# One matmul for the four turns of the negated maxima, and squares on ScalarE with pair sums in a ternary feed-forward stage

**Profile.** The page is one execution under the profiler, slowest core; times in us unless marked ns, Lnnn a source line. Parts: engine busy times, 40 slices in busy tenths (PEclk is TensorE's granted clock), DMA queues, the critical chain, the costliest instruction groups (busy, mean ns, idle before and its releaser), DMA issues.

```text
span 1256.1 us, 16191 instructions
## 1 busy us (share of the span) xinstructions
PE 1165.6 (93%) x5418; PEld 885.3 (70%) x5418; DVE 874.8 (70%) x1352; ACT 716.8 (57%) x892; POOL 287.8 (23%) x181
## 2 busy tenths in 40 slices
PE   2899999999999999999999999999997899789856
PEld 2577777777777777777777777777776677467735
DVE  6676766666767676666767666666765788768589
ACT  2455566566556666566555666566565444445664
POOL 5422221332111111112111111112111000245415
PEclk9999999999999999999999999999999799979987
DMA  5000000000000000000000000000000000000001
GB/s 164 20 20 20 3 9 0 0 0 0 0 0 0 0 0 0 0 0 0 0 0 0 0 0 0 0 0 1 1 1 1 1 1 1 1 1 1 1 0 34
DMA packets 9109, 8.73 MB, mean 7 GB/s; under 512 B 3026, under 2 KB 7828, under 8 KB 8980
## 3 DMA queue, kind: packets, MB, share of 16 engines
q1 hardware_dynamic: 4756, 6.40, 1.7%
q10 hardware_dynamic: 4320, 1.90, 0.6%
HBM read 7.25 MB, written 1.05 MB: 7 GB/s over the span
## 4 chain that ended last, share of the span: by engine, by line
PE 81%; DVE 10%; ACT 3%; issue 3%; DMA 1%; POOL 1%; ACTq 0%; DVEq 0%
PE ps L1090 21%; PE ps L1092 21%; PE ps L1091 20%; PE ps L1123 9%; PE ps L1361 2%; PE ps L1245 2%; PE ps L1376 2%; DVE max_part L841 2%; DVE act_lo L973 1%; DMA x_tok<-in_x_dram 1%; PE ps L1130 1%; PE ps L1097 1%; DVE hidden_sq_sum L1059 1%; DVE x_centred L800 1%; ACT x_centred L488 1%
## 5 line engine op out<-in xcount | busy, mean ns | idle before, releaser
L539 ACT ACTIVATE p_hi<-ps 128x1024 fp32r<-128x1024 f32 x256 | 262.9, 1027 | 349.1 <-PE ps L1092 349.1
L841 DVE TENSOR_REDUCE max_part<-ps 128x1 f32<-128x512 f32 x512 | 336.4, 684 | 81.9 <-PE ps L1123 81.4
L417 POOL TENSOR_TENSOR p_lo<-p_full,p_hi 128x1024 fp32r<-128x1024 f32 x64 | 151.9, 2395 | 714.5 <-ACT p_full L545 714.5
L545 ACT ACTIVATE p_full<-ps 128x1024 f32<-128x1024 f32 x256 | 260.6, 1018 | 0.0
L850 DVE TENSOR_TENSOR p_lo<-p_full,p_hi 128x1024 fp32r<-128x1024 f32 x192 | 241.3, 1257 | 27.3 <-ACT p_full L545 27.3
L1123 PE MATMUL ps<-ctxT_hi,q_hi 96*128 96x512 f32 x512 | 204.2, 408 | 6.7 <-DVE max_part L841 5.3
L1090 PE MATMUL ps<-p_hi,ctx_hi 128*97 128x512 f32 x512 | 205.4, 401 | 1.5 <-POOL p_lo L417 0.9
L1090 PE MATMUL ps<-q_hi,ctxT_hi 97*128 97x512 f32 x512 | 206.1, 403 | 0.5 <-DVE threshold L878 0.5
L1092 PE MATMUL ps<-q_hi,ctxT_lo 97*128 97x512 f32 x512 | 203.0, 396 | 0.0
L1091 PE MATMUL ps<-q_lo,ctxT_hi 97*128 97x512 f32 x512 | 202.4, 395 | 0.0
L1092 PE MATMUL ps<-p_hi,ctx_lo 128*97 128x512 f32 x512 | 202.3, 395 | 0.0
(11 more groups left out here) (239 smaller groups left out, 1334.2 us busy)
## 6 DMA issues: line engine op xcount, KB each, us to landing
weight_stage<-in_w_dram SPq DMA_DIRECT2D x3, 576.0 KB, 3.6
x_tok<-in_x_dram ACTq DMA_DIRECT2D x4, 256.0 KB, 12.3
out_dram<-x_tok SPq DMA_DIRECT2D x4, 256.0 KB, 2.3
ctxT<-in_ctxT_dram SPq DMA_DIRECT2D x1, 768.0 KB, 8.7
ctx_k<-in_ctx_dram ACTq DMA_DIRECT2D x1, 768.0 KB, 10.9
wq0T<-in_wq_dram SPq DMA_DIRECT2D x1, 512.0 KB, 3.8
wo<-in_wo_dram SPq DMA_DIRECT2D x1, 512.0 KB, 10.2
wk0T<-in_wk_dram SPq DMA_DIRECT2D x1, 384.0 KB, 5.1
```

The lines of the kernel that those rows point to most:

```text
L417: pool.tensor_tensor(p_lo[:, j % 4, :], p_f[:, j % 2, :], f32(p_hi[:, j % 4, :]), ALU.subtract).then_inc(pl_pool_done, 1)
L539: nc.scalar.activation(p_hi[:, j % 4, :], src, ACT.Exp, scale=SCORE0).then_inc(ph_done, 1)
L545: nc.scalar.activation(p_f[:, j % 2, :], src, ACT.Exp, scale=SCORE0).then_inc(pf_done, 1)
L841: nc.vector.reduce_max(mx_part[:, k // NC, k % NC:k % NC + 1], ps[:, max_bank(k, first), :], axis=AX).then_inc(mx_read, 1)
```

**Timings so far.**

| | before |
|---|---|
| time, median of 3 runs | 1260.25 us (1259.31 to 1260.79) |
| profiled execution | 1257.86 us, span 1256.1 us |
| granted TensorE clock, mean | 0.972 |
| busy: PE, DVE, ACT, POOL | 1165.6, 874.8, 716.8, 287.8 us |
| chain that ended last | PE 81%, DVE 10%, ACT 3%, issue 3% |

**Task.**

```python
# layer 0 attention: x (2048 x 128), context (2048 x 96), 8 heads of 128
sim = q @ k.T * 128 ** -0.5
mean = sim.mean(-1)
attn = softmax((sim - mean) * 1.5 + mean)        # rows of 2048 keys
x = x + concat_heads(attn @ v) @ Wout + bout
# layer 0: mixture of 16 experts; layer 1: attention inside each batch, MLP
...
# layer 1 feed-forward: 128 -> 512 -> 128 features
def ternary_linear(x, w):
    w_t = sign(w) * (abs(w) > 0.5 * mean(abs(w)))
    rms = sqrt(mean(x * x, -1))
    return (x / (rms + 1e-8)) @ w_t.T
x = x + ternary_linear(gelu(ternary_linear(layernorm(x), w_up)), w_down)
```

**Patch.** The four transposes of `neg_max`'s columns become one matmul with all four columns of `neg_max` (now rounded) as weights and the identity, read four times over, as 512 moving columns. It leaves four rows of 512; VectorE, in slot 6, multiplies them by a mask that keeps of row k only its own 128 queries, and writes them as rows 96 to 99 of `q_hi`. ScalarE's copy is gone. The keys get four rows of ones in place of one. GpSimd makes the rounded identity and the mask at the start.

In the ternary stage GpSimd has nothing left. ScalarE squares each unit where it rounded it before; VectorE does the rounding to `act_hi`, and adds the squares of two units in one operation, so 8 additions where 12 were. TensorE sums over the features once a pair, 8 times where it was 4.

```diff
         scratch = sb("scratch", [P, 1])
-        ctxT = sb("ctxT", [C + 1, N])
+        ctxT = sb("ctxT", [C + TC, N])
...
-        ctxT_hi = sba("ctxT_hi", [C + 1, N], F32R)
-        ctxT_lo = sba("ctxT_lo", [C + 1, N], F32R)
+        ctxT_hi = sba("ctxT_hi", [C + TC, N], F32R)
+        ctxT_lo = sba("ctxT_lo", [C + TC, N], F32R)
...
         A_lo = sba("A_lo", [P, H0, C], F32R)
         Bh = sba("B_h", [C + 1, H0, D + 1])
         Acur = sba("A_current", [P, 2, C], F32R)
-        q_hi = sba("q_hi", [C + 1, 2, W], F32R)
-        q_lo = sba("q_lo", [C + 1, 2, W], F32R)
+        q_hi = sba("q_hi", [C + TC, 2, W], F32R)
+        q_lo = sba("q_lo", [C + TC, 2, W], F32R)
         mx_part = sba("max_part", [P, TC, TC])
-        neg_max = sba("neg_max", [P, TC])
+        neg_max = sba("neg_max", [P, TC], F32R)
+        ident_r = sba("ident_rounded", [P, P], F32R)
+        tile_mask = sba("own_query_tile", [TC, W])
         o_sb = sba("o_sb", [C + 1, W])
         rden = sba("recip_den", [P, TC])
         pro = ExitStack()
...
         sb = sb_in(stack)
-        hsq = sb("hidden_sq", [P, 2, W])
+        hsq = sb("hidden_sq", [P, 4, W])
...
             pool.wait_ge(c_ones, 1)
-            pool.memset(ctxT[C:C + 1, :], 1.0).then_inc(c_ones, 1)
+            pool.memset(ctxT[C:C + TC, :], 1.0).then_inc(c_ones, 1)
             pool.wait_ge(c_ones, 2)
-            pool.memset(f32(q_lo[C:C + 1, :, :]), 0.0).then_inc(c_rest, 1)
+            pool.memset(f32(q_lo[C:C + TC, :, :]), 0.0).then_inc(c_rest, 1)
             pool.wait_ge(c_rest, 1)
             pool.memset(eps_ln[:], LN_EPS).then_inc(c_ones, 1)
             link(pool.memset(ident[:], 0.0))
             pool.affine_select(out=ident[:], in_=ident[:], compare_op=ALU.not_equal, fill=1.0, base=0,
                                pattern=[[-1, P]], channel_multiplier=1).then_inc(c_ident, 1)
+            pool.wait_ge(c_ident, 1)
+            pool.tensor_copy(ident_r[:], ident[:]).then_inc(c_ident, 1)
+            link(pool.memset(tile_mask[:], 1.0))
+            link(pool.affine_select(out=tile_mask[:], in_=tile_mask[:], compare_op=ALU.is_ge, fill=0.0, base=0,
+                                    pattern=[[1, W]], channel_multiplier=-P))
+            pool.affine_select(out=tile_mask[:], in_=tile_mask[:], compare_op=ALU.is_ge, fill=0.0, base=P - 1,
+                               pattern=[[-1, W]], channel_multiplier=P).then_inc(c_ident, 1)
             link(pool.memset(Bh[:], 0.0))
...
             o1_low(NC - 2)
             o1_low(NC - 1)
-
-            for u in range(NC * KT):
-                pool.wait_ge(g_done, u + 1)
-                n, m = divmod(u, KT)
-                c = n * (KT - 1) + m - 1
-                if m == 0:
-                    if n >= 2:
-                        pool.wait_ge(ss_done, n - 1)
-                    o = hsum[:, n % 2, :]
-                else:
-                    if c >= 2:
-                        pool.wait_ge(gadd_done, c - 1)
-                    o = hsq[:, c % 2, :]
-                pool.tensor_tensor(o, act_f[:, u % 4, :], act_f[:, u % 4, :], ALU.mult).then_inc(gsq_done, 1)
         @block.scalar
...
                 act.wait_ge(proj_done, n + 1)
                 copy(q_hi[0:C, i % 2, :], ps[0:C, Q_BANK, :]).then_inc(qh_done, 1)
-            def max_row(i, n):
-                act.wait_ge(negT_done, n + 1)
-                copy(q_hi[C:C + 1, i % 2, :], ps[0:1, Q_BANK, :]).then_inc(mrow_done, 1)
-
             def exps(i, j, first=False):
                 g = i * PAIRS + j
...
             copy(ctx_hi[:], ctx_k[:]).then_inc(ctx_hi_done, 1)
             load_function(ACT.Exp)
-            max_row(0, 0)
...
-                        if s == 6 and more:
-                            max_row(qb + 1, i + 1)
...
                 act.wait_ge(u_done, u + 1)
                 if u >= 4:
                     act.wait_ge(gl_done, u - 3)
-                    act.wait_ge(gsq_done, u - 3)
                 nc.scalar.activation(act_f[:, u % 4, :], ps[:, 4 + u % 2, :], ACT.Gelu).then_inc(g_done, 1)
-            def tern_high(u):
+            def tern_square(u):
                 act.wait_ge(g_done, u + 1)
                 if u >= 4:
-                    act.wait_ge(Y2_done, u - 3)
-                copy(act_hi[:, u % 4, :], act_f[:, u % 4, :]).then_inc(gh_done, 1)
+                    act.wait_ge(gadd_done, (u - 4) // 2 + 1)
+                nc.scalar.activation(hsq[:, u % 4, :], act_f[:, u % 4, :], ACT.Square).then_inc(gsq_done, 1)
             def tern_out(n):
                 act.wait_ge(Y2_done, KT * (n + 1))
...
             def tern_rms(n0, n1):
-                act.wait_ge(ss_done, n1)
+                act.wait_ge(ss_done, n1 * KT // 2)
                 i = slice(n0 * TC, n1 * TC)
                 nc.scalar.activation(row_std[:, i], ps[:, 0, i], ACT.Sqrt, scale=1.0 / FF).then_inc(std_done, 1)
             for u in range(NC * KT + 3):
                 if u < NC * KT:
                     gelu(u)
-                    tern_high(u)
+                    tern_square(u)
                 if u == NC * KT:
                     tern_rms(0, NC - 1)
                 if u >= 3 and (u - 3) % KT == KT - 1:
...
+            def max_rows(i, n):
+
+                dve.wait_ge(negT_done, n + 1)
+                nc.vector.tensor_tensor(q_hi[C:C + TC, i % 2, :], ps[0:TC, Q_BANK, :], tile_mask[:],
+                                        ALU.mult).then_inc(mrow_done, 1)
+
...
             max_join(NMX)
             q_low(0, 0)
+            dve.wait_ge(c_ident, 3)
+            max_rows(0, 0)
...
                             if s == len(MX_SLOTS) - 1:
                                 max_join(i * MXI + 2 * NMX)
+                            if s == len(MX_SLOTS):
+                                max_rows(qb + 1, i + 1)
...
-            def add_squares(u):
-                n, m = divmod(u, KT)
-                if m == 0:
-                    return
-                c = n * (KT - 1) + m - 1
-                dve.wait_ge(gsq_done, u + 1)
-                if m > 1:
-                    dve.wait_ge(gadd_done, c)
-                nc.vector.tensor_tensor(hsum[:, n % 2, :], hsum[:, n % 2, :], hsq[:, c % 2, :], ALU.add).then_inc(gadd_done, 1)
+            def tern_high(u):
+
+                dve.wait_ge(g_done, u + 1)
+                if u >= 4:
+                    dve.wait_ge(Y2_done, u - 3)
+                nc.vector.tensor_copy(act_hi[:, u % 4, :], act_f[:, u % 4, :]).then_inc(gh_done, 1)
+
+            def add_pair(v):
+
+                dve.wait_ge(gsq_done, 2 * v + 2)
+                if v >= 2:
+                    dve.wait_ge(ss_done, v - 1)
+                a, b = 2 * v % 4, (2 * v + 1) % 4
+                nc.vector.tensor_tensor(hsum[:, v % 2, :], hsq[:, a, :], hsq[:, b, :], ALU.add).then_inc(gadd_done, 1)
             for u in range(NC * KT + 1):
                 if u < NC * KT:
+                    tern_high(u)
                     low(gh_done, gl_done, u)
-                if u:
-                    add_squares(u - 1)
+                if u and u % 2 == 0:
+                    add_pair(u // 2 - 1)
             def tern_add(n0, n1):
                 dve.wait_ge(std_done, 1 if n0 == 0 else 2)
...
             def turn_max(n):
                 pe.wait_ge(negm_done, n + 1)
                 pe.wait_ge(ql_done, n + 1)
-                for k in range(TC):
-                    last = nc.tensor.transpose(ps[0:1, Q_BANK, k * P:(k + 1) * P], neg_max[:, k:k + 1], ident[:])
-                last.then_inc(negT_done, 1)
+                mm(ps[0:TC, Q_BANK, :].rearrange("t (a q) -> t a q", a=TC), neg_max[:],
+                   ident_r[:].unsqueeze(1).broadcast_to([P, TC, P]), start=True, stop=True).then_inc(negT_done, 1)
...
             last.then_inc(B_done, 1)
+            pe.wait_ge(c_ident, 2)
             turn_max(0)
...
-            def sum_squares(n):
-
-                pe.wait_ge(gadd_done, (KT - 1) * (n + 1))
+            def sum_pair(v):
+
+                n = v // (KT // 2)
+                pe.wait_ge(gadd_done, v + 1)
                 if n == NC - 1:
                     pe.wait_ge(std_done, 1)
                 for k in range(TC):
-                    last = mm(ps[:, 0, n * TC + k:n * TC + k + 1], hsum[:, n % 2, k * P:(k + 1) * P], ones_col[:],
-                              start=n == 0 and k == 0, stop=True, skip_group_check=True)
+                    last = mm(ps[:, 0, n * TC + k:n * TC + k + 1], hsum[:, v % 2, k * P:(k + 1) * P], ones_col[:],
+                              start=v == 0 and k == 0, stop=True, skip_group_check=True)
                 last.then_inc(ss_done, 1)
             def down(u):
...
                     pe.wait_ge(ln_lo, 4 * NC)
-                if u >= 4 and u % KT == KT - 1:
-                    sum_squares(u // KT - 1)
+                if u >= 4 and u % 2 == 0:
+                    sum_pair(u // 2 - 2)
                 if u >= 2 * KT and u % KT == 0:
                     turn_back(Y2_copied, u // KT - 2, u // KT - 1)
             turn_back(Y2_copied, NC - 1, NC)
```

(4 more changed lines are left out.)

**After the run.** New time over old: 0.9916, so faster.

The changed kernel takes 1250.42 us (1249.64 to 1251.97, 4 runs), beside 1260.52 us before in the same comparison: a ratio of 0.9916, 95% interval 0.9892 to 0.994, so some 10 us faster. The two profiled executions lie closer together: a span of 1250.0 us after (time 1251.97, the slowest of its four) against 1256.1 before (1257.86, faster than any other run of before). Their difference, 6.1 us, is what the traces can account for.

What follows compares the result with a forecast made beforehand. The prediction took TensorE to bound the attention loop and VectorE the ternary stage. From 1260.25 us it took off 6.3 for the loop and 3 for the ternary stage, giving 1251.0 us, 8 times in 10 between 1246.5 and 1255.0.

Steps and rivals of the forecast that it cites:

- The loop is bound by TensorE: Attention loop: TensorE bounds it, with matmuls starting 0.23 us apart and the chain that ended last 81% TensorE.
- The turn's saving: Attention loop: one 512-column matmul replaces four transposes, saving 0.20 us 31 times, 6.3 us in all, kept whole.
- the matmul behind the turn: Attention loop: turn and the one matmul behind it go from 0.67 to about 0.47 us, at the neighbours' pitch of 0.24.
- The new multiply: Attention loop, VectorE: takes some 0.7 us ahead of the block's last p_lo, which keeps 0.8 us to spare.
- the feared way to 1263 us: Attention loop: VectorE waits for the turn, p_lo comes some 0.4 us late per block, costing 12 us; slower given 0.03.
- The ternary stage's 3 us: Ternary stage: VectorE bounds it; with GpSimd still, 8 pairs take 26 us by TensorE instead of 29, about 3 saved.
- TensorE's 3.3 us a pair: Ternary stage: eight matmuls at 1.9 us, turns back and a feature sum at 1.09, 3.3 in all per pair of units.
- VectorE's 3.0 us a pair: Ternary stage, GpSimd still: two copies, two act_lo and one addition at 0.6 us each per pair of units.
- the lower clock until 1229 us: Ternary stage: TensorE was taken to run at the lower clock until 1229 us.
- The fear that doubled sums would take the gain away: Ternary stage: with TensorE at the lower clock, doubled feature sums could take away the gain, counted as 3 us.
- The root in front of the last additions: Ternary stage: ScalarE must load a table for the first three chunks' root before the last additions; 1 to 2 us may go.

**Why the prediction was right, and which of its terms were not.**

The prediction was 1251.0 us, from 6.3 us saved in the loop and 3 in the ternary stage; 1250.4 us was measured. The total was right, while both terms were off, in opposite directions, so part of the closeness is luck. Two stretches that the prediction put at nothing added 1.2 us (the start) and 2.0 us (code that the change doesn't touch).

**The main cause.** The change gains in two places that add up. With the ternary stage alone changed the kernel ran at 0.9939 of the time before (0.9917 to 0.996), with the turn alone at 0.996 (0.9945 to 0.9975); both together gave 0.9916 (0.9892 to 0.994). By the medians the ternary stage is the larger part, but the intervals overlap. In the loop it is TensorE's shorter turn. In the ternary stage it is the silence of GpSimd: the stage was bound by VectorE, whose work on the 16 units fell from 31.3 to 23.4 us. With GpSimd squaring every unit again into a spare buffer it was 35.8 us, the stretch from the last layer norm's scale to the end went from 39.2 to 49.4 us (44.0 before the change), and the kernel took 1.0012 of the time before. An estimate from the measured durations says the same: the old 16 act_lo (VectorE's low part of a unit) and 12 additions would take 19.3 us at the quiet 0.69, not 31.3; the rounding adds 6.8, and four additions fewer take 2.7 off.

**The loop is bound by TensorE, and a shorter turn shortens it.** Right. First to last `neg_max` fell from 883.4 to 878.9 us, and with a ScalarE copy put back in each block it was 878.1.

**The turn's saving, 0.20 us in each of 31 blocks, 6.3 in all (31 times 0.20 is 6.2), kept whole.** Over-sized: the trace has 0.14 at the turn that was read, and 4.5 in the loop. The step that failed is the matmul behind the turn. It was put in at the common pitch of 0.23 to 0.24 us; it took 0.31, as it had taken 0.32 behind the old four transposes, so only the turn itself shrank, from 0.35 to 0.22. In the changed kernel that matmul's weights wait for p_lo, the low part of the probabilities that VectorE makes: it ends at 500.67 us, 0.06 before the matmul starts, and the load comes 0.45 us behind the one ahead of it instead of the usual 0.23. Such a wait stands in 27 places between 100 and 900 us, 9.7 us in all. That an earlier p_lo would give the 0.08 back wasn't tried.

**The new multiply fits before the last p_lo.** Right: predicted 0.7 us long with 0.8 us to spare, measured 0.68 with 0.72. So the feared way to 1263 us, a p_lo that comes too late for TensorE, did not open.

**Left out: the start.** GpSimd's new mask work delays its last start-up sum of 2.34 us by 1.7 us, and that sum holds a VectorE operation on 4 columns for 2.29 us that takes 0.17 alone. The first `neg_max` came 1.2 us later; with the mask made behind the sum, 0.4 us later. The Trainium skill, "SBUF — State Buffer", section "Who interferes with whom", says that VectorE and GpSimd share a port pair of SBUF that whoever issues first holds for its whole instruction, while TensorE and ScalarE wait for nobody. The trace agrees: the sum starts first, at 13.58 us against 13.65, the tiny operation ends at 15.94 us and the sum at 15.92, and ScalarE's squares took 631 and 632 ns with GpSimd busy and quiet.

**The ternary stage's 3 us.** Right in mechanism, under-sized: 4.8 us by the traces of the kernels before and after, and 5.1 to 10.5 by the runs with that part alone changed. The step that failed is the sum of TensorE's 3.3 us a pair, 26 us in all: a feature sum was put in at its 1.09 us of busy time, where it takes 0.8 to 0.9 in the stream, and the turn back of a chunk's result, four transposes, belongs to every second pair only. Measured are 5.9 to 6.0 us for two pairs, 2.9 to 3.0 each. VectorE's 3.0 us a pair was too much as well: from start to start act_lo and the addition do take 0.6 us, but the copy that rounds takes 0.45, which makes 2.73. That TensorE ran at the lower clock until 1229 us was misread: the granted clock before was 1.00 from 1216 to 1224 us, then 0.75 and 0.82 up to 1232. The fear that doubled sums would take the gain away was groundless: in the changed kernel the clock was 1.00 from 1219 to 1239 us. That TensorE's stream now sets the pace was shown by leaving three of four column sums out of every second pair: TensorE then waited for VectorE's act_lo, and at most 0.23 of the 0.67 us cut from a chunk was gained, since VectorE is close behind.

**The root in front of the last additions.** Right: ScalarE's table load of 1.28 us and the root stand in the chain, and TensorE idles 1.98 us for them. The Trainium skill, "ScalarE: Activation LUTs", section "What ACT_TABLE_LOAD costs", gives about 1283 ns for the load and about 1380 ns for a drain with it; the load agrees, but the root starts 1.30 us after the load's start and the load 0.02 us after the square before it, so no drain shows here, and the measurement decides. The clock added something that the prediction did not have: after this wait the granted clock fell from 1.00 (1235 to 1239 us) to 0.70 and 0.50, the lower level, 1.2 GHz, and the eight matmuls of the next feature sum took 1.56 us instead of 0.8 to 1.0. With the ternary part alone changed the same wait was followed by a sum of 1.02 us at full clock, and root to end was 8.1 us instead of 9.9. Nothing in the two programs' last part differs. In the four profiled kernels with this very last part it took 39.2, 39.2, 37.1 and 36.7 us, against 44.0 and 45.6 with the old one, so the 4.8 us is the low end of what the traces show. In the first two the clock fell right behind that wait, in the others some microseconds later. Why, stays open.

**What to carry to other kernels.**

Before moving elementwise work to GpSimd because it idles, price what it does to VectorE: here 16 squares of 1.2 to 1.4 us stretched VectorE's operations on SBUF operands, act_lo by about 60%, the rounding by 73%, the additions by 15% with the squares of the experiment and by 71% with those of the kernel before, and giving them to ScalarE, with fewer additions, paid although VectorE took a copy in exchange. Several transposes of single columns can be one wide matmul against a repeated identity, if a mask sorts the rows out off the critical engine. When a piece of the bounding engine's stream is cut out, look for the operand that only just arrives, and for the engine that stands next: with the feature sums shortened, most of what was cut came back as waits for VectorE.

**What was not expected of the hardware.**

- Code that the change doesn't touch, between the last `neg_max` and the last layer norm's scale, took 286.4 us before and 286.6 with the ternary stage alone changed, but 288.4, 288.4, 288.5, 286.7, 290.4 and 291.3 in the six kernels with the new turn. The mean granted clock from 930 to 1160 us was 0.92 in the first two, and 0.90, 0.90, 0.90, 0.90, 0.89 and 0.91 in the others, so it does not sort them: the longest, 291.3, had 0.91. The stretch varies by up to 5 us, as much as the loop gained. Whether the new turn causes it, or one profile each is too few, stays open.
- VectorE's multiply of only 4 rows of 512 takes 0.68 us, as long as an addition of 128 rows of 512. Eight matmuls of one column, each behind a full weight load, take 0.79 us in the chain at full clock and 1.50 to 1.56 at the lower.
